# Softmax denominators moved from TensorE products of ones to float32 sums on VectorE, with two key blocks per visit

**Trace summary.** How to read it: one execution, slowest core, us unless ns; L and a number is a source line. 1 busy time by engine, 2 the same in 40 slices (tenths; PEclk the granted TensorE clock), 3 DMA queues, 4 the chain that set the end, 5 groups by cost and what they waited for, 6 DMA issues and landing times.

```text
span 4631.9 us, 59233 instructions; the slowest of 8 cores (4618.2 to 4631.9 us)
## 1 busy us (share of the span) xinstructions
PE 4433.6 (96%) x21522; PEld 1851.0 (40%) x21522; DVE 1041.7 (22%) x1624; ACT 1611.1 (35%) x2053; POOL 447.4 (10%) x851
## 2 busy tenths in 40 slices
PE   6999999999999999999989999999998999999998
PEld 2444333444443343444434433344443443444443
DVE  3241111111422112111333311111113112111214
ACT  2324443333333433333322244433332333333332
POOL 1101010011010010110011100010010110111000
PEclk9999999999999999999999999999999999999999
DMA  7535343445544443444484444343345433444343
GB/s 146 94 67 80 48 69 58 64 67 77 127 87 73 67 69 60 65 73 64 85 150 85 76 63 65 56 68 63 59 78 127 67 66 61 64 72 69 60 69 91
DMA packets 146467, 352.67 MB, mean 76 GB/s; under 512 B 17416, under 2 KB 17544, under 8 KB 144656
## 3 DMA queue, kind: packets, MB, share of 16 engines
q0 software_dynamic: 121856, 297.92, 41.3%
q1 hardware_dynamic: 24336, 50.97, 3.4%
HBM read 629.90 MB, written 16.78 MB: 140 GB/s over the span
## 4 chain that ended last, share of the span: by engine, by line
PE 85%; ACT 4%; DMA 4%; issue 3%; DVE 2%; SPq 1%; ACTq 0%; DVEq 0%; POOLq 0%
PE pA L438 35%; PE pB L527 34%; PE pV L507 4%; PE pV L511 2%; DMA out<-xt 2%; PE pA L479 2%; PE pS L493 2%; ACT L611 2%; PE pA L493 1%; ACT X L630 1%; ACT h L611 1%; DMA ows<-ow 1%; PE pS L408 1%; DMA obc<-ob 1%; PE pS L378 1%
## 5 line engine op out<-in xcount | busy, mean ns | idle before, releaser
L527 PE MATMUL pB<-W,h 128*128 128x512 bf16 x8192 | 1893.9, 381 | 11.4 <-DVE y L817 11.4
L438 PE MATMUL pA<-xn,W 128*128 128x512 bf16 x8192 | 1806.4, 379 | 49.0 <-ACT h L611 49.0
L821 DVE TENSOR_TENSOR y<-pB,y 128x512 f32<-128x512 f32 x960 | 662.7, 690 | 3075.9 <-PE pB L527 3075.9
L527 PEld LDWEIGHTS pB<-W,h 128*128 128x128 bf16 x8192 | 757.6, 98 | 1075.2 <-issue 247.8
L438 PEld LDWEIGHTS pA<-xn,W 128*128 128x128 bf16 x8192 | 778.9, 98 | 1005.4 <-issue 86.5
L611 ACT ACTIVATE h<-pA,b1s 128x512 bf16<-128x512 f32 x1024 | 697.3, 687 | 1174.4 <-PE pA L438 1173.7
L262 POOL DMA_DIRECT2D W<-w x512 | 270.3, 529 | 1625.7 <-PE pA L438 1612.6
L630 ACT ACTIVATE X<-pA 128x1024 bf16<-128x1024 f32 x256 | 261.5, 1022 | 323.5 <-PE pV L512 323.5
L268 POOL DMA_DIRECT2D W<-w x256 | 135.3, 535 | 2328.8 <-PE pB L527 2307.1
L630 ACT ACTIVATE X<-pS 128x1024 bf16<-128x1024 f32 x256 | 262.2, 1024 | 274.9 <-PE pV L512 274.3
L611 ACT ACT_TABLE_LOAD x60 | 77.0, 1283 | 454.0 <-PE pA L438 435.0
(11 more groups left out here) (113 smaller groups left out, 1520.3 us busy)
## 6 DMA issues: line engine op xcount, KB each, us to landing
W<-w POOLq DMA_DIRECT2D x512, 256.0 KB, 4.2
W<-w POOLq DMA_DIRECT2D x256, 512.0 KB, 7.5
xt<-x SPq DMA_DIRECT2D x64, 256.0 KB, 3.5
out<-xt SPq DMA_DIRECT2D x64, 256.0 KB, 3.7
xt<-x SPq DMA_DIRECT2D x24, 512.0 KB, 4.7
qws<-qw POOLq DMA_DIRECT2D x32, 256.0 KB, 5.6
ows<-ow POOLq DMA_DIRECT2D x7, 1024.0 KB, 12.5
y<-x SPq DMA_DIRECT2D x8, 512.0 KB, 13.4
```

Source lines behind the costliest of these rows:

```text
L438: mm = e.matmul(A[i % 2], W1[:, u, cc, :], xn[half][:, cc, ts * 512:(ts + 1) * 512], start=(cc == 0), stop=(cc == 7))
L527: mm = e.matmul(B[i % 2], h[:, u, t * 128:(t + 1) * 128], W2[:, dh, u, :], start=(u == 0), stop=(u == 7))
L821: e.tensor_tensor(out=y[:, dh, t, :], in0=B[i % 2], in1=y[:, dh, t, :], op=ALU.add).then_inc(s_y, 1)
```

**Starting point.**

- time, median of 3 runs: 4642.79 us (4635.55 to 4651.48)
- profiled execution, time / span of its slowest core: 4633.42 us / 4631.9 us
- spans of the 8 cores: 4618.2 to 4631.9 us
- TensorE busy: 4433.6 us (96%)
- ScalarE busy: 1611.1 us (35%)
- VectorE busy: 1041.7 us (22%)
- GpSimd busy: 447.4 us (10%)
- chain that ended last, by engine: TensorE 85%, ScalarE 4%, DMA 4%, issue 3%, VectorE 2%
- granted TensorE clock, mean of the slowest core: 0.993

**Computes.**

```python
def _L0_attn_ref(x, q_w, q_b, ..., conv_w, conv_b, out_w, out_b):   # x: 16 x 2048 x 1024, 16 heads of 64
    q = x @ q_w.T + q_b
    xd = conv1d(x, conv_w, stride 2, depthwise) + conv_b             # 1024 keys
    k = xd @ k_w.T + k_b
    v = xd @ v_w.T + v_b
    att = jax.nn.softmax(jnp.einsum('bhnd,bhmd->bhnm', q, k) * scale, axis=-1)
    out = jnp.einsum('bhnm,bhmd->bhnd', att, v)
    return out @ out_w.T + out_b

def _L0_ffn_ref(x, gate_w, ..., w1, b1, w2, b2):                     # 8 experts, each of width 2048
    ...
    h = gelu(jnp.einsum('nd,edh->neh', xf, w1) + b1)
    y = jnp.einsum('neh,ehd->ned', h, w2) + b2
    return (y * norm_g[:, None, None]).sum(axis=1)

xn = layernorm(x)
return x + attn(xn) * silu(ffn(xn))
```

**Change tried.**

- The product with ones per key block goes. VectorE adds the key blocks of `X` up in `acc` (128x1024, float32): seven additions per job. It then splits the sum into two bf16 parts (`hl`, a copy and a subtraction), and TensorE multiplies those with ones once per job, in four matmuls that land in the banks of stage 2, which now follow a table (`RG`, `RD`).
- TensorE visits the job after every second group, with two key blocks each time: first the values of the two blocks before, then the scores of two new ones.
- The value products of successive jobs go to `pV0` and `pV1` in turn. In a chunk with two jobs, the denominators of the second come after the first group of the next chunk.
- The exponential of a block now also waits for the sum that read its half of `X` before. `qw` is one buffer instead of two, and the convolution's accumulators lie in `acc`.

```diff
+DEFER = {}
+for _g in range(NGC):
+    if NJOB[_g] == 2:
+        DEFER[_g + 1] = JB[_g] + 1
+
+
+def ring_table():
+    rg, rd, user = {}, {}, []
+    for g in range(NGC):
+        for i in range(16):
+            rg[g, i] = len(user)
+            user.append(("y", 16 * g + i + 1))
+            if i == 0 and g in DEFER:
+                rd[DEFER[g]] = len(user)
+                user.append(("den", DEFER[g]))
+            if i == 10 and NJOB[g]:
+                rd[JB[g]] = len(user)
+                user.append(("den", JB[g]))
+    return rg, rd, user
+
+
+RG, RD, RUSER = ring_table()
...
-        qw = sb("qws", [128, 2, 8, 128], BF16)
+        qw = sb("qws", [128, 8, 128], BF16)
         q = sb("q", [128, 2, 512], BF16)
         X = sb("X", [128, 2, 1024], BF16)
-        lnd = sb("lnd", [128, 512], F32)
-        RB = sb("RB", [128, 512], F32)
+        hl = sb("hl", [128, 2, 1024], BF16)
+        acc = sb("acc", [128, 1024], F32)
...
+        cacc = [acc[:, 0:512], acc[:, 512:1024]]
+        RB = hl.bitcast(F32)[:, 0, :]
+        PV = [pV0, pV1]
...
-                    if j == 0:
-                        e.wait_ge(s_h, 16 * gc + 15)
-                    else:
-                        e.wait_ge(s_ao, n - 1)
-                    pq = A[0] if j == 0 else M[3]
+                    e.wait_ge(s_qw, 16 * (g + 1))
+                    e.wait_ge(s_h, 16 * gc + 15 + j)
                     for cc in range(8):
-                        mm = e.matmul(pq, qw[:, g % 2, cc, :],
+                        mm = e.matmul(A[j], qw[:, cc, :],
                                       xn[half][:, cc, (n % 2) * 512:(n % 2) * 512 + 512],
                                       start=(cc == 0), stop=(cc == 7))
                     mm.then_inc(s_qp, 1)
...
-                def score(k):
-                    n, kc = k // 8, k % 8
+                def scores(bt):
+                    n, kc = bt // 4, 2 * (bt % 4)
                     pr = (n % 16) // 2
                     if kc == 0:
-                        e.wait_ge(s_q, n + 1)
+                        e.wait_ge(s_q, JB[gc] + nj)
                         e.wait_ge(s_k, 16 * (b + 1))
                         e.wait_ge(s_h, 16 * gc + 16)
-                    if k >= 2:
-                        e.wait_ge(s_ex, k - 1)
-                    e.matmul(SL[k % 2][:, 0:512], kf[0:64, pr, kc * 128:(kc + 1) * 128],
-                             q[0:64, n % 2, :], start=True, stop=True)
-                    e.matmul(SL[k % 2][:, 512:1024], kf[64:128, pr, kc * 128:(kc + 1) * 128],
-                             q[64:128, n % 2, :], start=True, stop=True).then_inc(s_sc, 1)
-
-                def values(k):
-                    n, kc = k // 8, k % 8
+                    for d in range(2):
+                        if bt > 0:
+                            e.wait_ge(s_ex, 2 * bt - 1 + d)
+                        ks = slice((kc + d) * 128, (kc + d + 1) * 128)
+                        e.matmul(SL[d][:, 0:512], kf[0:64, pr, ks],
+                                 q[0:64, n % 2, :], start=True, stop=True)
+                        e.matmul(SL[d][:, 512:1024], kf[64:128, pr, ks],
+                                 q[64:128, n % 2, :], start=True, stop=True).then_inc(s_sc, 1)
+
+                def values(bt):
+                    n, kc = bt // 4, 2 * (bt % 4)
                     pr = (n % 16) // 2
-                    e.wait_ge(s_ex, k + 1)
+                    pv = PV[n % 2]
                     if kc == 0:
-                        e.wait_ge(s_ao, n)
-                        e.wait_ge(s_q, JB[gc] + nj)
+                        if n >= 2:
+                            e.wait_ge(s_ao, n - 1)
                         e.wait_ge(s_v, 16 * (b + 1))
-                    st, sp_ = kc == 0, kc == 7
-                    e.matmul(pV0[0:64, :], vp[:, kc, pr * 128:pr * 128 + 64], X[:, k % 2, 0:512],
-                             start=st, stop=sp_)
-                    e.matmul(pV0[64:128, :], vp[:, kc, pr * 128 + 64:pr * 128 + 128],
-                             X[:, k % 2, 512:1024], start=st, stop=sp_)
-                    e.matmul(pV1[0:64, :], ones[:, 0:64], X[:, k % 2, 0:512], start=st, stop=sp_)
-                    e.matmul(pV1[64:128, :], ones[:, 0:64], X[:, k % 2, 512:1024],
-                             start=st, stop=sp_).then_inc(s_av, 1)
-
-                k0, k1 = 8 * JB[gc], 8 * JB[gc + 1]
+                    for d in range(2):
+                        e.wait_ge(s_ex, 2 * bt + d + 1)
+                        st, sp_ = kc + d == 0, kc + d == 7
+                        e.matmul(pv[0:64, :], vp[:, kc + d, pr * 128:pr * 128 + 64],
+                                 X[:, d, 0:512], start=st, stop=sp_)
+                        e.matmul(pv[64:128, :], vp[:, kc + d, pr * 128 + 64:pr * 128 + 128],
+                                 X[:, d, 512:1024], start=st, stop=sp_).then_inc(s_av, 1)
+
+                def ring_free(r):
+                    if r >= 2:
+                        kind, v = RUSER[r - 2]
+                        if kind == "y":
+                            e.wait_ge(s_y, v)
+                        else:
+                            e.wait_ge(s_rb, 2 * v + 1)
+
+                def denominators(n):
+                    r = RD[n]
+                    ring_free(r)
+                    e.wait_ge(s_sum, 9 * (n + 1))
+                    for d in range(2):
+                        e.matmul(B[r % 2][0:64, :], ones[:, 0:64], hl[:, d, 0:512],
+                                 start=(d == 0), stop=(d == 1))
+                        mm = e.matmul(B[r % 2][64:128, :], ones[:, 0:64], hl[:, d, 512:1024],
+                                      start=(d == 0), stop=(d == 1))
+                    mm.then_inc(s_den, 1)
+
+                b0, b1_ = 4 * JB[gc], 4 * JB[gc + 1]
                 for i in range(16):
...
-                    if 16 * gc + i >= 2:
-                        e.wait_ge(s_y, 16 * gc + i - 1)
+                    r = RG[gc, i]
+                    ring_free(r)
                     for u in range(8):
-                        mm = e.matmul(B[i % 2], h[:, u, t * 128:(t + 1) * 128], W2[:, dh, u, :],
+                        mm = e.matmul(B[r % 2], h[:, u, t * 128:(t + 1) * 128], W2[:, dh, u, :],
                                       start=(u == 0), stop=(u == 7))
                     mm.then_inc(s_l2, 1)
+                    if gc in DEFER and i == 0:
+                        denominators(DEFER[gc])
+                    if nj and i == 10:
+                        denominators(JB[gc])
                     if nj:
                         if c == 13 and i == 0:
                             e.wait_ge(s_gv, 10 * p + 1)
-                        if i == 0:
-                            score(k0)
-                        if k0 + i + 1 < k1:
-                            score(k0 + i + 1)
-                        if i >= 1 and k0 + i - 1 < k1:
-                            values(k0 + i - 1)
+                        if i % 2 == 0:
+                            bt = b0 + i // 2
+                            if b0 < bt <= b1_:
+                                values(bt - 1)
+                            if bt < b1_:
+                                scores(bt)
...
-                    values(k1 - 1)
+                    values(b1_ - 1)
...
+                def inverse(n):
+                    e.wait_ge(s_den, n + 1)
+                    e.activation(out=RB, in_=B[RD[n] % 2], func=AF.Ln).then_inc(s_rb, 1)
+                    e.wait_ge(s_rb, 2 * n + 1)
+                    e.activation(out=RB, in_=RB, func=AF.Exp, scale=-1.0).then_inc(s_rb, 1)
+
+                if gc in DEFER:
+                    inverse(DEFER[gc])
                 k0, k1 = 8 * JB[gc], 8 * JB[gc + 1]
                 for k in range(k0, k1):
+                    n, kc = k // 8, k % 8
+                    if k == k0 + 10:
+                        inverse(n - 1)
                     e.wait_ge(s_sc, k + 1)
                     if k >= 2:
                         e.wait_ge(s_av, k - 1)
+                        e.wait_ge(s_sum, 9 * n + max(1, kc - 2) if kc >= 2 else 9 * n - 3 + kc)
                     if k % 256 == 0:
                         e.wait_ge(s_kv, 32 * (b + 1))
                     e.activation(out=X[:, k % 2, :], in_=SL[k % 2], func=AF.Exp,
                                  scale=SCALE_ATT).then_inc(s_ex, 1)
-                    m = k - 1 if (k < k1 - 1 or nj == 1) else k
-                    if (k % 8 == 0 and k > k0) or k == k1 - 1:
-                        n = (k - 1) // 8 if k < k1 - 1 else k // 8
-                        e.wait_ge(s_av, 8 * (n + 1))
-                        if n > 0:
-                            e.wait_ge(s_rb, 2 * n)
-                        if n % 32 == 0:
-                            e.wait_ge(s_cv, 64 * (b + 1))
-                        e.activation(out=lnd[:, :], in_=pV1[:, :], func=AF.Ln).then_inc(s_rb, 1)
-                        e.wait_ge(s_rb, 2 * n + 1)
-                        if n > 0:
-                            e.wait_ge(s_ao, n)
```

(87 more changed lines are left out.)

**Estimate beforehand.** The prediction took TensorE to bound stage 2. Savings of 184 us on visits and 28 us on waits, less 41 us of denominator products and 38 us of waiting, gave 133 us less: about 4510 us, range 4465 to 4565.

**After the run.** The edit saved 3.6% of the run time.

The changed kernel takes 4477.56 us (median; 4472.0 to 4481.38). Against runs of the kernel before on the same chip the ratio is 0.9642, with a 95% interval of 0.9616 to 0.9668: 166 us less than 4643 us, between 154 and 178. In some executions one die, or both, run at a lower granted clock and take some hundred us more; these are left out of all ratios and times here.

What follows compares the result with a forecast made beforehand.

Steps and rivals of the forecast that it cites:

- The step "a visit saves 0.72 us": TensorE, stage 2: two key blocks with two groups take 4.70 us instead of 5.42, over 256 visits 184 us less.
- The step "the first exponentials no longer hold the scores, 28 us": Stage 2, chunk start: values come two groups later, so the scores' 28.3 us wait for the first exponentials should go.
- The step "41 us of products and 38 us of waiting": Stage 2, denominators: 64 products of 0.64 us add 41 us; 0.6 us waiting per job behind VectorE adds 38 us.
- The step "VectorE keeps up": VectorE, stage 2 loop: two additions of 1.25 us and two evictions make 3.9 us, within two groups' 4.7 us.
- The rival: VectorE, stage 2: 2.5 us additions make 6.4 us instead of 4.7, losing 430 us, about 4940 us; chance of slower 0.05.

**Why the prediction was right, and where its reasons were not.**

The prediction was 4510 us, 133 less than before; measured were 4477.56 us and 166 less. The direction and the mechanism held: TensorE bounds stage 2, a visit with two key blocks and no ones products takes less of it, and the denominator products give a part back. The forecast was 33 us too high. Of these, 14 lie in stage 2 of the 50 chunks that have jobs (called the stages here), where 147 us were gained instead of 133; the other 19 lie outside these stages and stay open.

**The main cause: visits of two key blocks.** Put into the kernel before alone, with every product of ones kept on TensorE, they made it 118 us faster (ratio 0.9746) and shortened the stages by 125 us. The whole change gives 147 us there, so the move of the denominators adds 23 us on top. The sums alone, with visits of one block, gave 51 us (ratio 0.9891). Each visit before went from the form of the stage (128 rows, 128 columns) to the scores (64 rows) to the values and ones (64 columns) and back. The first pair of another form started 0.32 us after the pair ahead, one of the same form after 0.22 to 0.24; each of the three changes cost about 0.1 us. With the ones kept and two blocks to a visit, two blocks and two groups took 5.08 instead of 5.42 us, and the waits for exponentials and for the output of the first job, 36.5 us in all before, were gone. That accounts for the gain: 0.34 us in each of 256 visits is 87 us, with the waits 124 of the 125. The Trainium skill, "TensorEngine Tiling (Array Packing)", section "Key Properties", says that changing the tiling mode drains the engine; the traces agree that a change costs time, with the 0.32 us against 0.22 to 0.24, and do not show whether a drain is the reason.

**The step "a visit saves 0.72 us".** It was put together from starts in the timeline before: 4.70 us for two blocks and two groups after the change instead of 5.42. Measured were 4.65. That is 195 us (from the unrounded starts) instead of 184 by the same count of 256 visits. By the prediction's prices, 0.24 us for a ones pair and 0.08 for a change of form, 123 of the 184 us came from the ones and 61 from the form. Measured were 0.43 us per visit for the ones (5.08 to 4.65), 110 us, and 87 for the form; so the form was priced too low and the ones too high.

**The step "the first exponentials no longer hold the scores, 28 us".** It held. The values come two groups after their scores, and TensorE's waits on exponentials went from 28.3 to 3.1 us. The wait of a second job's values for the output of the first, 8.2 us before, went as well; the prediction had left it out. It also went with the ones kept and `pV0` alone, so the later values took it away and not the banks in turn. Together 33 us.

**The step "41 us of products and 38 us of waiting".** The stages leave 195 + 33 - 147 = 81 us for both, where the prediction had 79 (its 0.64 us per product counts the change of form twice, into it and out of it); read from the starts of the groups around the products it is 84. But they come in a way that it had not seen whole. In a chunk with one job the two groups and the product took 5.06 us (1639.13 to 1644.19 in the trace) where two groups alone take 3.46, so the product cost 1.6 us, more than the 1.24 forecast. In a chunk with two jobs it cost 0.9 us for the first job, and about 0.9 for the second, whose product is put off into the next chunk. Without the ones in its visits a job saves 4 times 5.08 - 4.65 us, 1.7 us. So in the chunks with one job the move of the denominators pays for itself and no more: their stage takes 34.12 us, against 34.25 with the ones kept. Nearly all of its gain is in the 14 chunks with two jobs (39.41 against 40.75 us).

**The step "VectorE keeps up".** It held: an addition over 1024 columns took 1.22 us, where 1.25 had been estimated, and TensorE's waits within the visits come to 3.1 us. The rival, additions of 2.5 us that hold TensorE up, did not come. The Trainium skill, "VectorE: DVE Perf Modes", in the section on the fixed extra latency of SBUF operands, gives (N+151)/0.96 ns for an fp32 tensor_tensor addition; from it I estimate 1224 ns for N = 1024, and the trace agrees with 1220 to 1226, though the additions here read one or two bf16 operands.

**What the sums cost.** With six of seven additions cut to 8 columns (the denominators then incomplete) the stages got 23.5 us shorter, nearly all of it at the denominator products, which cost 61 us then instead of 84. The waits before the product went, 32 us, and 17 us came back behind it, since a short product in a ring of two banks meets the eviction of the group ahead. With the sums at full width, moving the product two groups back did not help: the stages got 39 us longer, about half of it in the four chunks where the gating steps stand in the queues of VectorE and ScalarE.

**What stays open.** Of the 166 us, 19 lie outside the stages. There the six kernels run differ by up to 26 us, the two with the old parts outside being the longest, but the cores of one trace by 14 to 37 us; whether the change has a share in the 19 us is not shown. Nor do the gains add up: visits alone give 125 us in the stages, sums alone 46, both 147. Of the 24 us that the two share, 8 are the wait of the second job's values, which each takes away alone, and 8 more come from the denominator products, which cost 84 us in the changed kernel and 76 with visits of one block. The last 8 were not traced.

**What to carry to other kernels.**

Where small products of another shape are laid between the groups of a large one, count the changes of shape, not only the products: fewer and longer visits can give more than taking products away (here 125 us in the stages against 46, each alone), and need no other engine. When a product is taken off the bounding engine, price what must come back in its place, in one-off products, bank turns and waits behind the helper's queue; here that took back nearly all of it in the chunks with one job. A term that is right in sum can still be wrong in its parts, and only running each part alone shows which of them to keep.

**What was not expected of the hardware.**

- A change of a matmul's form cost about 0.1 us each time (0.32 against 0.22 to 0.24 us from start to start, before and after the change), also between pairs without any wait.
- With six of seven sums cut to 8 columns, a product of two matmul pairs, 0.24 us from start to start, brought a wait of 0.46 us for the group behind it in a ring of two PSUM banks, though VectorE was idle for 0.89 us before the eviction that ended the wait.
